# Causal scores from float16 parts, and two feed-forward units begun in the last attention round

### What does this kernel compute?

```python
Qr, Kr = rotate(x @ Wq.T), rotate(x @ Wk.T)          # x: layernorm of the input
scores = Qr @ Kr.T / sqrt(256), masked above the first upper diagonal
x = x + softmax(scores) @ V
x = x + cross_attention(layernorm(x), ctx, mask)
h = act_quant(layernorm(x)) @ weight_quant(w1).T
h = silu(depthwise_conv1d(h, taps=3) + conv_b)
x = x + act_quant(h) @ weight_quant(w2).T
```

### What was edited?

The rotated queries and keys are scaled by a power of two, which is worked out at the start from the norms of the weights, and split into a float16 high part (a copy on ScalarE) and a float16 low part (a subtraction, on VectorE for the first two blocks, on GpSimd for the other six). A score is the sum of three float16 products, high by high, high by low and low by high, where there was one float32 product; the scale is taken back in the exponential. The rotations go to scratch places, two of them in the upper halves of the probability buffers, which are cleared later. The layer norm of the second block of rows moves ahead of the first rotations in the plan. In the last round of the cross attention, four pieces (two units of 768 rows) of the feed-forward stage are computed with all three taps on VectorE; the level transposes move two steps earlier, and those of tiles 8 to 11 move into the feed-forward stage. There the loop begins with the third unit; SiLU and the largest magnitudes of the first units come later, and the moments of the last rows come behind the fourth unit. The table load for the square root that stood at the end of the cross attention is dropped.

```diff
-        add(-2, "ln0 ln1 ctx0 ctx1 nm0 nm1 kv0 turn0 turn1 kv1 qk1 zp0 zp1 kv2 qk0 kv3 v0 v1 ln2 ctx2 ctx3 ln3 ln4")
-        add(-1, "nm2 kv4 kv5 turn2 turn3 zk0 zk1")
-        add(0, "qk3 qk2 kv6 kv7 zk2 zk3")
-        add(1, "v2 v3 ctx4 ctx5 kv8 zt0")
+        add(-2, "ln0 ln1 ctx0 ctx1 nm0 nm1 ws0 kv0 turn0 turn1 wt0 kv1 wu0 ln2 qk1 kv2 nm2 qk0 ctx2 ctx3 kv3 ql1 v0 ql0 v1 turn2 turn3 kv4")
+        add(-1, "zp0 zp1 kv5 qk3 ln3 ln4")
+        add(0, "ql3 qk2 kv6 kv7 zk0 zk1")
+        add(1, "ql2 v2 v3 ctx4 ctx5 kv8 zk2 zk3 zt0")
...
-        add(6, "v4 v5 kh0 kh1 kh2 kh3 qm0")
-        add(7, "kf0 kf1 kh4 kh5 qt0 qt1")
-        add(8, "kf2 kf3 kh6 kh7 q0 q1 nm4")
+        add(6, "v4 v5 ql5 kh0 kh1 kh2 kh3 qm0")
+        add(7, "kf0 kf1 kh4 kh5 qt0 qt1 ql4")
+        add(8, "kf2 kf3 kh6 kh7 q0 q1 nm4 zq1 zq0")
...
+        q_parts = [[area.place(f"qT_{part}{i}", [P, CH, BANK], FP16) for part in ("high", "low")] for i in range(2)]
+        k_parts = [area.place(f"kT_{part}", [P, CH, T], FP16) for part in ("high", "low")]
...
+                    elif kind == "ql":
+                        act.wait_ge(qk_rotated, 2 * (RANK[n] + 1))
+                        if n % 2 == 0 and n >= 4:
+                            act.wait_ge(s_full, PER * (n // 2 - 1))
+                        nc.scalar.activation(parts_of(n)[0], turned_at(n), ACT.Copy).then_inc(qk_high, 1)
...
+                    elif kind == "ql" and RANK[n] >= 2:
+                        high, low = parts_of(n)
+                        pool.wait_ge(qk_high, RANK[n] + 1)
+                        for c in range(CH):
+                            nc.gpsimd.tensor_tensor(low[:, c, :], turned_at(n)[:, c, :], high[:, c, :], ALU.subtract).then_inc(qk_low, 1)
...
+                if RANK[n] in (2, 3):
+                    dve.wait_ge(qk_low, CH * (RANK[n] - 1))
+                if RANK[n] == 6:
+                    dve.wait_ge(q_full, 2)
+                if RANK[n] == 7:
+                    dve.wait_ge(qt_full, 2)
...
-                    nc.vector.tensor_tensor(o, i, tab[:], ALU.mult).then_inc(qk_read, 1)
+                    nc.vector.scalar_tensor_tensor(o, i, by, tab[:], ALU.mult, ALU.mult).then_inc(qk_read, 1)
...
+            def weight_sums():
+                dve.wait_ge(wa_loaded, 16)
+                v_steps.then(nc.vector.tensor_tensor(wa_square[:].rearrange("p j c d -> p c j d"), wa_sb[:, :, 0:2, :], wa_sb[:, :, 0:2, :], ALU.mult))
+                nc.vector.tensor_reduce(wa_norm[:], wa_square[:].rearrange("p j c d -> p j (c d)"), AX.X, ALU.add).then_inc(sums_ready, 1)
+            def part_units():
+                dve.wait_ge(norms_read, 1)
+                v_steps.then(nc.vector.tensor_scalar(wa_norm[:], wa_norm[:], PART_LEAST, None, ALU.max))
+                v_steps.then(nc.vector.reciprocal(part_unit[:], wa_norm[:]))
+                v_steps.then(nc.vector.tensor_scalar(part_unit[:], part_unit[:], PART_TOP, None, ALU.mult))
...
+                pe.wait_ge(qk_low, CH * (max(RANK[2 * tb], RANK[2 * kb + 1]) + 1))
+                q_high, q_low = [part[:, :, i % PER * P:(i % PER + 1) * P] for part in q_parts[tb % 2]]
+                k_high, k_low = k_parts
                 for b in range((wide + BANK - 1) // BANK):
                     cols = slice(b * BANK, min((b + 1) * BANK, wide))
                     lo, hi = max(cols.start, i * P), cols.stop
-                    nc.tensor.matmul(s_ps[:, cols], q[:, 0, :], kT[:, 0, cols], start=True, stop=False)
-                    if hi > lo:
-                        nc.tensor.matmul(s_ps[:, lo:hi], ident_b[:], causal[:, lo - i * P:hi - i * P], start=False, stop=False)
-                    last = nc.tensor.matmul(s_ps[:, cols], q[:, 1, :], kT[:, 1, cols], start=False, stop=True)
+                    for c in range(CH):
+                        nc.tensor.matmul(s_ps[:, cols], q_high[:, c, :], k_high[:, c, cols], start=c == 0, stop=False)
+                        if c == 0 and hi > lo:
+                            nc.tensor.matmul(s_ps[:, lo:hi], ident_b[:], causal[:, lo - i * P:hi - i * P], start=False, stop=False)
+                        nc.tensor.matmul(s_ps[:, cols], q_high[:, c, :], k_low[:, c, cols], start=False, stop=False)
+                        last = nc.tensor.matmul(s_ps[:, cols], q_low[:, c, :], k_high[:, c, cols], start=False, stop=c == CH - 1)
...
-LT_STEPS = {8: (0, 1), 9: (2, 3), 11: (4, 5)}
+LT_STEPS = {6: (0, 1), 7: (2, 3)}
+AHEAD_STEP = 8
...
-            preload(ACT.Sqrt)
...
+                nc.vector.tensor_scalar(to, h[:, 1:1 + AHEAD_PIECE], cw_scaled[:, 3 * f + 1:3 * f + 2], cb_sb[:, f:f + 1],
+                                        ALU.mult, ALU.add).then_inc(cross.ahead_centre, 1)
+                dve.wait_ge(cross.ahead_centre, n + 1)
+                nc.vector.scalar_tensor_tensor(to, h[:, 0:AHEAD_PIECE], cw_scaled[:, 3 * f:3 * f + 1], to, ALU.mult, ALU.add).then_inc(cross.ahead_left, 1)
+                dve.wait_ge(cross.ahead_left, n + 1)
+                nc.vector.scalar_tensor_tensor(to, h[:, 2:2 + AHEAD_PIECE], cw_scaled[:, 3 * f + 2:3 * f + 3], to, ALU.mult, ALU.add).then_inc(cross.ahead_done, 1)
...
+                for c in range(CH):
+                    for part in range(2):
+                        last = nc.tensor.matmul(lt_banks[n % 2][:, 0:AHEAD_PIECE + 2], w1q[:, c, f * P:(f + 1) * P],
+                                                cross.xT[part][:, c, a:a + AHEAD_PIECE + 2], start=c == 0 and part == 0, stop=c == CH - 1 and part == 1)
+                last.then_inc(cross.ahead_full, 1)
...
-LAST_LEVELS = 5
+CATCH_UP = AHEAD + 3
+LAST_LEVELS = FT - 2
 ON_VECTOR = (FINAL - 2, FINAL - 1) + tuple(range(FINAL + 3, UNIT_COUNT))
+def reads_at(i):
+    lag = 2 * (i - CATCH_UP)
+    if lag < 0:
+        return []
+    return [n for n in (lag, lag + 1) if n < i - 1] if lag + 1 <= i - 2 else [n for n in (i - 2,) if n < UNIT_COUNT]
...
+                if i == AHEAD + 2:
                     quantiser.roots(act, last_tiles, 2)
                     preload(ACT.Silu)
-                if 1 <= i <= UNIT_COUNT:
+                    for n in range(AHEAD + 1):
+                        silu(n)
+                elif i == AHEAD + 3:
+                    silu(i - 2)
+                    silu(i - 1)
...
-            for t in range(QT):
-                heads.moments(dve, (QB - 1) * QT + t, ROUNDS)
-            dve.wait_ge(quantiser.moments_done, TILES)
-            quantiser.variances(last_tiles)
-            for i in range(UNIT_COUNT + FT + 10):
+            for i in range(AHEAD, UNIT_COUNT + FT + 10):
+                reads = reads_at(i)
                 if i < UNIT_COUNT:
-                    sides(i)
-                if i == 1:
+                    left(i)
+                for n in reads[:-1]:
+                    largest(n)
+                if i < UNIT_COUNT:
+                    right(i)
+                if i == AHEAD + 1:
+                    for t in range(QT):
+                        heads.moments(dve, (QB - 1) * QT + t, ROUNDS)
+                    dve.wait_ge(quantiser.moments_done, TILES)
+                    quantiser.variances(last_tiles)
+                if i == AHEAD + 2:
                     dve.wait_ge(quantiser.std_ready, 2)
                     quantiser.normalise(dve, QB - 1, normed[:])
+                for n in reads[-1:]:
+                    largest(n)
                 if i == LAST_LEVELS:
-                    for m in (6, 7):
+                    for m in (4, 5, 6, 7):
                         dve.wait_ge(lt_full, m + 1)
                         copy_levels(nc, y_ps[m % 2][:], turned_levels(quantiser.parts, xT, m)[1]).then_inc(lt_copied, 1)
-                if 0 <= i - 2 < UNIT_COUNT:
-                    largest(i - 2)
                 b, k = divmod(i - FT, FT)
                 if 0 <= b < NB and k == 2:
```

More of the change, by code:

```diff
@@ L53 @@
 AX = mybir.AxisListType
+LATE = 2 * 8224 + 2048 + 64 + 1024
+AHEAD = 2
+AHEAD_WIDE = 6 * P
+AHEAD_PIECE = AHEAD_WIDE // 2
 def keys_in(kt):
@@ L112, in __init__ @@
         self.lt_copied = sem("lt_copied")
+        ahead_end = late.end - LATE
+        ahead = Map(nc, ahead_end - AHEAD * AHEAD_WIDE * 4, ahead_end)
+        self.ahead = ahead.place("conv_ahead", [P, AHEAD, AHEAD_WIDE])
+        self.ahead_full = sem("ahead_full")
+        self.ahead_centre = sem("ahead_centre")
+        self.ahead_left = sem("ahead_left")
+        self.ahead_done = sem("ahead_done")
         self.feats_at = area.at
@@ L198 @@
 LEAD = 16
+PART_TOP = 32768.0
+PART_LEAST = 1e-12
 PER = TILES // QB
@@ L280, in write @@
         add(11, "kf8 kf9 kh12 qk6")
-        add(12, "kf10 kf11 v6 v7 qz0")
-        add(13, "kf12 feats0 qs1")
+        add(12, "kf10 kf11 v6 v7 ql7 qz0")
+        add(13, "kf12 feats0 qs1 ql6")
         add(14, "zv2 zv3")
@@ L308, in write @@
         add(NG, "q6 q7")
-PSUM_KINDS = ("turn", "qk", "wq", "v", "ctx", "kv", "pk", "kf", "qt", "q", "feats", "max", "rows")
+PSUM_KINDS = ("turn", "wt", "qk", "wq", "v", "ctx", "kv", "pk", "kf", "qt", "q", "feats", "max", "rows")
```

(102 more changed lines are left out.)

63 lines of the change are left out of this document (37 added, 26 removed).

### Where does the old version spend its time?

How to read it: one execution, slowest core, us unless ns; L and a number is a source line. 1 busy time by engine, 2 the same in 40 slices (tenths; PEclk the granted TensorE clock), 3 DMA queues, 4 the chain that set the end, 5 groups by cost and what they waited for, 6 DMA issues and landing times. The chain is left out here.

```text
span 928.9 us, 17988 instructions
## 1 busy us (share of the span) xinstructions
PE 838.8 (90%) x7086; PEld 373.3 (40%) x7086; DVE 727.9 (78%) x1386; ACT 639.8 (69%) x1153; POOL 194.3 (21%) x264
## 2 busy tenths in 40 slices
PE   8989889999798799999999999999999998957666
PEld 5556656555455323222232222222232222325444
DVE  4746754645344789999999999999999997559976
ACT  1223534213222789999999999999999999855783
POOL 2321333000000001033123313331001001611661
PEclk9999999999998889999999999999999998988997
DMA  9000000000000200000000000000000000000002
GB/s 292 24 23 0 2 1 1 1 1 1 0 1 1 91 2 1 2 2 2 2 1 3 2 1 2 2 2 1 2 2 2 2 2 1 2 0 1 1 13 79
DMA packets 8993, 13.29 MB, mean 14 GB/s; under 512 B 1037, under 2 KB 7118, under 8 KB 8654
## 3 DMA queue, kind: packets, MB, share of 16 engines
q1 hardware_dynamic: 8910, 12.15, 3.9%
HBM read 9.92 MB, written 2.10 MB: 13 GB/s over the span
## 5 line engine op out<-in xcount | busy, mean ns | idle before, releaser
L1384 ACT ACTIVATE xprobs<-xs_ps 128x512 f32<-128x512 f32 x819 | 435.9, 597 | 28.1 <-PE xs_ps L1515 14.4
L1412 DVE TENSOR_REDUCE part_max<-m_ps 128x1 f32<-128x512 f32 x704 | 426.6, 678 | 13.6 <-PE m_ps L1491 11.7
L1526 PE MATMUL xo_ps<-xprobs,values_sb 128*32 128x256 f32 (+1 forms) x3328 | 268.8, 394 | 12.2 <-ACT outT L1360 6.9
L1515 PE MATMUL xs_ps<-q_feats,key_feats 52*128 52x512 f16 x819 | 246.4, 386 | 5.6 <-ACT xprobs L1384 4.1
L1491 PE MATMUL m_ps<-key_feats,q_feats 50*128 50x512 f16 x704 | 216.0, 384 | 0.0
L1526 PEld LDWEIGHTS xo_ps<-xprobs,values_sb 128*32 128x32 f32 (+1 forms) x3328 | 67.5, 108 | 150.3 <-ACT xprobs L1384 124.4
L1515 PEld LDWEIGHTS xs_ps<-q_feats,key_feats 52*128 52x128 f16 x819 | 54.2, 94 | 178.1 <-ACT xprobs L1384 142.8
L549 ACT ACTIVATE probsT<-tp 128x512 f32<-128x512 f32 (+3 forms) x43 | 23.4, 544 | 134.0 <-PE tp L956 134.0
L970 PE MATMUL o_ps<-v_sb,probsT 128*128 128x256 f32 x302 | 78.5, 386 | 3.5 <-DVE x_sb L792 3.4
L970 PEld LDWEIGHTS o_ps<-v_sb,probsT 128*128 128x128 f32 x302 | 52.9, 190 | 15.2 <-issue 7.0
L1191 POOL TENSOR_TENSOR normal<-out_sb,xtotal_inv 128x256 f32<-128x256 f32 x16 | 9.9, 619 | 213.3 <-DVE xtotal_inv L1201 213.3
(11 more groups left out here) (259 smaller groups left out, 1058.4 us busy)
## 6 DMA issues: line engine op xcount, KB each, us to landing
out_dram<-x_sb SPq DMA_DIRECT2D x8, 256.0 KB, 2.1
x_sb<-x_dram SPq DMA_DIRECT2D x3, 512.0 KB, 9.8
cos_sb<-cos_dram SPq DMA_DIRECT2D x4, 256.0 KB, 5.3
sin_sb<-sin_dram SPq DMA_DIRECT2D x4, 256.0 KB, 5.4
ctx_sb<-ctx_in_dram SPq DMA_DIRECT2D x1, 1024.0 KB
q_feats<-max_rows SPq DMA_DIRECT2D x64, 2.0 KB
w1f<-w_dram SPq DMA_DIRECT2D x1, 1024.0 KB, 5.6
w2f<-w_dram SPq DMA_DIRECT2D x1, 1024.0 KB, 7.6
```

Source lines behind the costliest of these rows:

```text
L1384: nc.scalar.activation(probs[n % 2][0:keys, h, :], score_bank(r, k, h)[0:keys, :], ACT.Exp, scale=1.0 / GAIN).then_inc(exps_done, 1)
L1412: nc.vector.tensor_reduce(parts[:, t, h, c:c + 1], bank[:], AX.X, ALU.max).then_inc(max_read, 1)
L1515: nc.tensor.matmul(score_bank(r, k, h)[0:keys, :], key_feats[half, (r % GROUPS * HG + h) // 2, k * P:k * P + keys], q_feats[r % GROUPS][ha ...
L1526: last = nc.tensor.matmul(o_ps[h * 32:(h + 1) * 32, cols], values_sb[0:keys, k, g * HG + h, :], probs[n % 2][0:keys, h, cols], start=k == ...
```

### What were the times without the change?

| | |
|---|---|
| median of 3 runs | 932.12 us (930.74 to 932.32) |
| the profiled execution: own time, span | 930.88 us, 928.9 us |
| granted TensorE clock, mean | 0.974 of full speed |
| TensorE, VectorE, ScalarE, GpSimd busy | 90%, 78%, 69%, 21% of the span |

### What did the forecast say?

The prediction took the causal attention, the first 300 us, to be bound by TensorE. It summed 932 - 10 (products) + 2 (start) - 1.3 (table load) - 2 (fewer waits) to about 920.5 us, 8 in 10 between 911 and 930.

### Did it help?

The kernel needs nearly the same time, 0.16% more.

The changed kernel takes 932.35 us (median of 20 runs, 931.01 to 937.73) and the kernel before 931.66 us (20 runs, 930.56 to 933.31). The ratio is 1.0016, with a 95% interval of 1.0008 to 1.0023: no gain, but a loss of 0.16%, small and just clear of noise. 920.5 us had been predicted. The profiled execution of the changed kernel took 933.87 us (span 932.1 us, mean granted clock 0.969).

A forecast was written before the change was run, and what follows sets the result against it.

The forecast's parts named there:

- TensorE bounds the attention, and the products save about 10 us: Causal attention, first 300 us: score products fall from 59 us in float32 to 49 us as three float16 products.
- The float16 column: Score products in the causal attention: 0.47 ns per column, from eight float16 instructions with 3,080 columns in 1.46 us.
- The start costs 2 us: Start of the causal attention: weight norms, units and first low parts lengthen the way to the first scores by 2 us.
- Feed-forward gains 3.3 us: Around the start of feed-forward: 1.3 us from the dropped table load and 2 us from fewer waits.
- the dropped table load: End of the cross attention: dropping it takes 1.3 us from ScalarE's last work before feed-forward.
- the units put into the last round of the cross attention: Two units done early take away four VectorE operations of 1.02 us; moved moments and level copies return about 3.5 us.
- The 2 us counted for fewer waits behind the start: Behind the start of feed-forward: fewer waits there were to save 2 us more.
- The stated way to be slower: Causal attention: 3.5 us behind each rotation, awaited on all eight blocks, adds 28 us, giving 948 us; chance of slower 0.10.

### Why was the prediction wrong?

The main cause: float16 products are worth 13.4 us, and the making of their parts, with the order of work that goes with it, takes all of it back in the first 128 us of the attention. With the three products alone, none of the parts and the old order of work, the kernel took 917.5 us (0.985 of before, 0.9827 to 0.9873). With the parts and the new order, but the power of two a constant, it took 925.9 us; with the power of two worked out from the weights, 930.9 us, the time of before (0.9996); with the feed-forward part on top, 932.35 us.

*TensorE bounds the attention, and the products save about 10 us.* This was right, and the size somewhat low. From the row maximum of tile 7 to that of tile 15, both in the causal attention, the changed kernel is 9.8 us quicker than before, and the kernel with the products alone 10.5 us; over the whole run that kernel gained 13.4 us. The float16 column was priced too high, as the 1.46 us behind its 0.47 ns hold the last product's latency. At the 0.42 ns between the starts of successive products the same sum gives an estimated gain of 15 us. (The columns counted over both halves of the depth are 34,846, not 34,848, which changes nothing.) With two of the three products left out as well, the changed kernel fell by 14.7 us, so the products still bound it.

*The start costs 2 us.* This is the step that failed. By the row maximum of tile 7, of 16 tiles of queries, the changed kernel is 11.5 us late where the products alone are 1.4 us early: 12.9 us, not 2. The prediction put 2 us for the longer way to the first scores, without a sum behind it, and took the room on the other engines as free. But each new operation lies in a chain (weight norms, rotation, high part, low part, scores), in a fixed order on each engine. The first row maximum came 7.5 us late, TensorE idled 10 us more than before up to tile 7, and after a wait its granted clock fell to 0.5, the lower of its two levels: four matmuls took 3.35 us instead of 1.88 us. The Trainium skill (TensorE: Matmul & The Clock Gate, section "What's actually happening") says that activity is what releases the half-rate state; the trace agrees in that the first of these stretches follows a wait of 3.25 us, and the profiled execution of the kernel before has none ahead of 275 us. The clock's share of the loss was not isolated by a run. An estimate bounds it: at a mean clock of 0.96 over the 127.8 us up to that row maximum, TensorE lost at most some 5 us of full-speed time (127.8 x 0.04), so the waits are the greater part of the 12.9 us.

*Which part of the start it is.* Working out the power of two costs 4 to 5 us (930.9 against 925.9 us; 3.9 us by the ratios to the kernel before, 0.9996 and 0.9954). The other 8.4 us, between 925.9 and 917.5 us, belong to the parts together with the new order; they were not split further. The layer norm ahead of the rotations is not it by itself: with it moved back behind them, the kernel took 934.2 us. In its trace ScalarE makes the first high part only behind the square root of the moved layer norm, at 32.0 us instead of 26.0 us.

*Feed-forward gains 3.3 us.* This was wrong in sign. That part alone made the kernel 0.19% slower (0.07% to 0.31%). Ahead of the hidden rows the terms held in kind: in its trace the dropped table load gives back 1.5 us (1.3 us predicted) and the units put into the last round of the cross attention cost 0.7 us. The 2 us counted for fewer waits behind the start are the term that failed. VectorE's waits for transposed rows rose from 4.6 to 11.0 us, and the longest, 3.5 us instead of 0.95 us, lies in a stretch where TensorE ran at half clock and the kernel before did not. Its three executions with the highest mean clock (0.980 to 0.982) took 930.8 to 932.2 us, the other nine 933.1 to 936.1 us. But at 0.974 it still took 933.1 and 933.8 us where the kernel before took 930.8 to 931.3 us. Whether the clock at that place or the new order of reads makes the loss stays open.

*The stated way to be slower*, that scores or ScalarE wait for the parts on all eight blocks and 28 us come on top, did not happen: by the profile TensorE waited 0.3 us for low parts of the keys in the whole attention, and the lag falls from tile 7 on. The waits lay at the start, where VectorE makes the parts of the first two blocks, and in the work that follows up to tile 7.

### What carries over to other kernels?

Price a cheaper matmul together with the chain that makes its operands, and follow that chain at the place where it is first needed: there nothing is in hand to fill TensorE. Here the first row maximum came 7.5 us late, while the low parts of the keys held TensorE up by 0.3 us in all. Room on an engine in the mean is no room in its queue: look at what stands ahead of the new operation there, and whether a bank is held meanwhile. A constant that can be known ahead of the launch (here a power of two, 4 to 5 us) should not be worked out in front of the first product.

### What did the runs show of the hardware?

Shorter matmuls can lose half of their gain to the clock. With one float16 product per score instead of three, an estimated 29 us of columns were left out (two products of 34,846 columns at the 0.42 ns between successive starts) and 14.7 us came back. Up to tile 7 the mean granted clock fell from 0.96 to 0.91 and behind it from 1.00 to 0.93, so that TensorE was busy only 18.0 us less; its idle time grew by 3.4 us. The waits in front of such stretches were short: 1.72 us and 2.42 us ahead of two of them in the changed kernel.

A VectorE operation that reads and writes only SBUF took longer beside GpSimd. Normalising four tiles took 2.64 us at 23.27 us, when GpSimd's rotation ran until 25.12 us, and 1.38 us with GpSimd idle, in the same kernel:

```profile
72.38 1.38 DVE L708 TENSOR_SCALAR normed<-x_sb,meanvar,rstd 128x256 f32<-128x256 f32 x4
```

The Trainium skill (SBUF — State Buffer, section "🔬 SBUF: two separate sides") tells of a port pair that GpSimd and VectorE, in some of its operations, hold in turn for a whole instruction; the row agrees with that, 1.26 us longer beside a GpSimd operation of 1.32 us.
